# The additions of the last batch's probabilities, and the last four tiles, on VectorE in place of GpSimd

## What was changed

In the last batch the 16 additions into `sums` run on VectorE with a semaphore of their own (`late_sum`), and the three additions that finish each of the four tiles of the last chunk run on VectorE too (`last_step`, `last_done`). GpSimd keeps all the others. The order strings of TensorE, VectorE, ScalarE, GpSimd and SyncE are new from end to end; the last TensorE, VectorE and GpSimd lines are shown.

```diff
+LAST = TILE[1, NN - 1, 0]
...
     b, q = divmod(Q, NQ)
+    b = 0 if b == NB - 1 else b
...
 PE_ORDER = steps(
...
-    "z7SSY6SVSSl5SY1SSY7SY0SSVSSVSSVSSVSV5VVY2Y3Y5Y6J1JJJY7Y0z1l2Y5Y3Y6Y1Y0Y7Y2Y5"
+    "Y5SVSSz0SY1SY6SSl0SY7SSVSSVSSVSSVSSV1VVY5Y2Y3Y0J6JJJY7Y1z5l2Y3Y0Y6Y7Y1Y5Y2Y3"
...
 DVE_ORDER = (
...
-    "MGMGGGMGMGGGGGMMGGGGGGGGGGGGGGGGJCCCCzzzCzMBCCCmmmmmmmRCCCCCCCCDDDCCCCCCCCCCCCGGGGGGGGGGGGGGGGGGGGGGGGGGDDDC"
-    "CCCCCCCJzzzzmmmmmmmCCCCCCCCCCCCGGGGGGGGGGGGGGGGGGGGGGGGGGCCCCCCCCCCCCCCCC"
+    "DMMAAGGGGGGGGGGGGGAGGAGGGGGGGGGAMAAMGAGMCJMCBCCCCCCzzzRCzmmmmmCmmCCCCCCDDDCCCCCCCCACACCCACAACCCAAGAGGGGGGGGG"
+    "GGGGGGGGGGGGGGGGCCCCDDDCCCCCCCCJzzzzmmmmmmmCCCCGGGGGGGGGGGGGGGGGGGGGGGGGGCCCCCFCCFCFFCFCCCFFCFCCCFFFF"
...
 POOL_ORDER = (
...
-    "FFYAAAAAAAFAFFFFFYmmYYAAAAAAFAAmmFFFFFFFFFFFYFFFAAAAAAAAFFFFFFYFFFFFFmmFFFFFFFFFFFFFFFFFFFF"
+    "FFFYAAAAAAAFFFFFFYmmYYFFFFFFmmFFFFFYFFFFFFFFFFFFFFFFYFFFFFFmmFF"
...
+        def summing(b):
+            return late_sum if b == NB - 1 else sum_step
+
+        def wait_finished(engine, tile):
+            if tile >= LAST:
+                engine.wait_ge(last_done, tile - LAST + 1)
+            else:
+                need(engine, tile_done, tile + 1)
...
+            def finish_tile(f, n, t, i):                      # VectorE
+                tile = TILE[f, n, t]
+                pair, before = pair_sum[:, tile % 2], 2 * (tile - LAST)
+                if i == 0:
+                    dve.wait_ge(act_picked, (tile + 1) * HALF)
+                    dve.wait_ge(dve_picked, (tile + 1) * HALF)
+                    wait_finished(dve, tile - 2)
+                    V.tensor_tensor(pair, dve_sum[:, tile % NTB, 1:3], scaled[:, tile % NTB, 2:4], ALU.add)\
+                        .then_inc(last_step, 1)
+                elif i == 1:
+                    dve.wait_ge(last_step, before + 1)
+                    V.tensor_tensor(pair[:, 0], pair[:, 0], pair[:, 1], ALU.add).then_inc(last_step, 1)
+                else:
+                    dve.wait_ge(last_step, before + 2)
+                    V.tensor_tensor(x_out(f, n)[:, t, :], pair[:, 0], dve_sum[:, tile % NTB, 0], ALU.add)\
+                        .then_inc(last_done, 1)
+
+            def add_weights(b, q, j, pair):                   # VectorE
...
+                dve.wait_ge(p_ready, b * NS + QSTART[q] + weights_at(q, j)[2 * pair + 1][0] + 1)
...
+                if j > 1:
+                    dve.wait_ge(late_sum, sum_done(b, q, j, pair) - 2)
+                V.tensor_tensor(into, first if j == 1 else into, new, ALU.add).then_inc(late_sum, 1)
```

More of the change, by code:

```diff
@@ L184 @@
 PE_ORDER = steps(
[L185 to L194, removed]
@@ L195 @@
-    "6M0Y5Y1Y7Y6Y0Y5M1M7Y6Y0SM1V7SSVVSSQ5Y6SSY1SW0M7SSY5SR6VSM7SM0M5M1M6SVM7M0Q5M1M6VR7SM0SM5M1SM6SVSSM0M5M1SM6VS"
-    "SM7M0M5SM1SM6M7M0SM5SV1SVVSM6SM7M0M5SM1SV6M7M0SM5M1SJ7JSJSR0VM5JM1SVSVSM0M5M7SSM1M6M0SV5SSM7M1SM6SVSVSM0Vz7M"
-    "1M6M0SSM5M7Y1Sl6SSM0z5SSM7M0lSM5SY7M0M5SVVM0M5SSVJ0JJSSY5SJVSSY6SM0SY1SVSSY7SSR0Y5Y6V0VVSSY1SY7SY5SY6SSY0SY1"
-    "z7SSY6SVSSl5SY1SSY7SY0SSVSSVSSVSSVSV5VVY2Y3Y5Y6J1JJJY7Y0z1l2Y5Y3Y6Y1Y0Y7Y2Y5"
+    "X2PPL3X6Y7L2Y5PY6Y3Y7Y5Y6Y3Y7Y5Y6Y3Y2PY7Y5Y6UUx1Q3Q2K7W0X5Y6Y1L3Y2M0M7M5M0M7M5x0M7M5M0M7Q5M0Q7M0W5K0M7M5X7M0"
@@ new lines @@
+    "M5M7M0LM5M7M0M5R7M0Y5Y0M7M7M3M7R6Y1SY6SSM5Y7SSM5Y0SM1SM5SM1SM7SM5M6M1SV7M5M6M0SM1VM5M6M0M1SM5SVVSSM6M0M1SM7Y"
+    "5SY6x0SM1SM7M5M0M6M1V7M5M0M6M1VVM5R0VY6Y1Y5Y0M7Y6SSM1Q7M5J0Q6M1SJW5K7SX1SJSM6M5M7JVM1SM6M5SM0M7M1SM6VSM5M0SM"
+    "7SY1SSM6x5SSVSM0M7M6Q5SSM0VSL7SSM6M0M5SVR6SSM0M5M6SK0V5SSR6VVSSM0M6Q5SX0SSVSW6SSM5VSM5M0Y6SSM5LSSVSSM0M5SVSS"
+    "M0Y5SSVSSY0Y7M1M6SM0Y5SSV1SSR6VVSSM0M6M7SM5SM1M0SM6SJ7JSJM5M1SJV0SVM6M5M1SM7SM6VM5SM1SVSM7M6M5SM1M0M7SV6M5M1"
+    "M0SM7VM5M1M0VVz7M5Y1M0R6Y7Y5M0M6l1z7M0M5M6lM7M0Y5SY6M7SY0SJ7JSJM5SSVSSY6SM0SVJSY5SSM0M7M1M6SVSSM5M0Y7SSVY1SS"
@@ new lines @@
+    "M6M5M0SY7M6M5SVSY1x0SY6Y5SY0SV7VW1Q6K5VR1Q6Y5Y7X0Y1x5Y6M7M0M1SK5SM7M0SW1M7Y0L6M5M1SM7M0SM5SVSM1Q7SSQ0SVSSX5M"
+    "1M7SSVSM1LSSM7M5M0M1VSSM7Y5SSY0Y5VSSR1M0Y5Y7SSM0Y1SM6SY5M0M7V6VVY1M0M5R7Y6SSY7M1M0SY5M7SY6M1M0M7SSY5M1M6SY0Y"
+    "7SY1M5Y6J0M7JM5SJM1JSSV7VM6SM5M1SVM0M6VM5SY1Y0SY6SM7V5M1SM6M0SM7M1SVVVR6Y0Y7z1M5M6M0l7M1M5SSx6M0SM1SK6M5SSVM"
+    "0Q1M6z5M0M6SSM1M5lQ0SM6M1SVSM5M6SM1SM5VW6SM1SY0SSx5M1SSVSM6SM5M1M7SK6Y5SM1SM0SVR7SY6M1J5M0JM7JM1JM6M0Y7SSY1S"
+    "M5SY6SY0SSM5Y7Y6Y1Y5M0Y7Y6M1M0M5V7VVR1Q0Q5M6SW7SSM1Y6SM0M7SM5M1M0SSVVVR7SSM5Y1M0SM6M7M5SM0SM6VM1M7M5Y0SSM6M1"
@@ L199 @@
+    "VM7M5SM0SM6M1SM7SM5M0SV6VVSSM1M7M5M0SM6SM1M7SM5SV0SM6SJ1R7JJJM5SSM6VSSVVSSM7M1M5SM6SM0M7SM1SM5SM6V0VM7SM1M5S"
+    "M6M7SM1VM5M6SM7SVSSz1M5Sz6Sl0SlSSY1SY7SSVSSVSSVSSM5VSSVSSM6J5SJSJM6JY0M6Y1Y5Y6R0V7Y1Y0VVY5SSY6SY1SY0SY7SY6SS"
+    "Y5SVSSz0SY1SY6SSl0SY7SSVSSVSSVSSVSSV1VVY5Y2Y3Y0J6JJJY7Y1z5l2Y3Y0Y6Y7Y1Y5Y2Y3"
 )
 DVE_ORDER = (
-    "XXXXNNNNNNNXXXXNNNNNNNXXXXXXXXNNNNNNNGGGGGGGGGGGGGGGGGGGGGGGGGGGGGGGGGGGGCCGCGCGGGGGGGPPCCCCxGGCCCGGCxGCGCCC"
-    "GxCPCPCCxnnnnnnPnCxCCCCCCCXXXXPPCxCCCxQQKxnnnnnnnXXXXNNNNNNNMMMMMMMMMMMMQQMMKMMMMMGMGGGMGGGGMGGGMGGRGGGGGGGG"
@@ L203 @@
[L203 to L207, removed]
@@ L208 @@
-    "CCCCCRMMxDMxDDCCCCMMMMxnnnnnnMnQMQKMMMMMMGGMMMMMMMGGMGGMMBMMGGGGGGGMGMGGMGGGGGGGGGGCMCCCKMMMCCRJCCMMzMCCzCCz"
-    "zCCCCCCCCMMCCCCMDDDCCCQCMCCCCRMMMMMMMQMMMMMMRMMMMMMMMMMMMDDMDMMMMMMMBMRMJMzzzzmmDMMMmMmMDMmmmDMMMMDDMMMDMMMM"
-    "MGMGGGMGMGGGGGMMGGGGGGGGGGGGGGGGJCCCCzzzCzMBCCCmmmmmmmRCCCCCCCCDDDCCCCCCCCCCCCGGGGGGGGGGGGGGGGGGGGGGGGGGDDDC"
-    "CCCCCCCJzzzzmmmmmmmCCCCCCCCCCCCGGGGGGGGGGGGGGGGGGGGGGGGGGCCCCCCCCCCCCCCCC"
+    "XXXXNNNNNNNXXXXNNNNNNNXXXXXXXXNNNNNNNGGGGGGGGGGGGGGGGGGGGGGGGGGGGGGGGGGGGGCCCCGGGGPPGGGGCCCCxGGGCCCCGGxGCCCC"
@@ new lines @@
+    "GxCCCCxnnnnnnnCCCCxCCCXCXXPPXCPPCCCPxxQxQnnnnKnnnXXXXNNNNNNNMMMMMMMMMMMQMQMKMMMMMGGMGGMGGMGMGGGGGMGGGGRGGGGG"
+    "GGGMGGMCCCCCCCRCMxMCCMxCCCMCMCCMMMMxMMxXMXMMMnMnMnMnnnMnDMMMMMCCCCDBXXMMMMMMxDMMMMMRDCCCCDDCCCMCxCCCCMMQxMQx"
+    "nnnnnnnXKXXXMMJMMMMMMMMMMBMNNNMNNNNzzzzMMMMQMMMRMMMKRDMMDDQMMMMGGGGGGGGGGGGMMGGGGMGGGGGGGGGGCCCCCCCCMMMCRxCC"
+    "CxDDDMMMMMxMMMMJzzzzmmmmmmmMMMMMMMDMMMMMDMMMMDMMMMDBDMDMRCCCCMMxMMMnMMGCCCMGCnGnCGGCCCGMGGGxGGGGGxGGGMGGGGGG"
+    "GGJGzCCzCCMMMMnnMnnMzzCCCMMCMMMBCxCCCxnnCnnnCCnCnQKDDDCRCCCQCCCCMMMMMKMCCCCMMMMMMQMMQMGGGGGGGMMMGGGGGGGGMCGC"
@@ new lines @@
+    "CCGMGGGGGMGGRGCGCCCMCCCMCMMDDDCCRCCMMCCCCMMMxCMCxCCMMMMCCCCxCCMCCMMxnMnnJzzzznnnnmmmmmmmxMMMMMDMDCDCCCCCCCMx"
+    "MMMBMxMDRDDCCCCMMMMxnnnnnnnMMMKMMMQMMMGGGGGGMMMGMGGMMQMGGMGGGGGGGGMGGGGGGGMMMBMKCCCMCMRMMMMJMMzzzzCCCMCCCCCM"
+    "CCCCCCCCMCCCCMMMDDRDMQQMCMMMMMCCCRMMMMMMMMMCCMCCMMMMMMMMMMDMMMMMDDMMBMMRJMzzzzmmmmmmmMDDDMMMMMMMMMMMMMMMMMDD"
+    "DMMAAGGGGGGGGGGGGGAGGAGGGGGGGGGAMAAMGAGMCJMCBCCCCCCzzzRCzmmmmmCmmCCCCCCDDDCCCCCCCCACACCCACAACCCAAGAGGGGGGGGG"
+    "GGGGGGGGGGGGGGGGCCCCDDDCCCCCCCCJzzzzmmmmmmmCCCCGGGGGGGGGGGGGGGGGGGGGGGGGGCCCCCFCCFCFFCFCCCFFCFCCCFFFF"
@@ L212 @@
 )
 ACT_ORDER = (
[L214 to L218, removed]
@@ L219 @@
-    "CCEEOEEQEEECCCEEWECREEEQEEEEREEEEEEEEEEOEEEEEEEEREEOEEEEEEEEmmmEmEmmmmzOEEEEEzEEEElEEEEEECCCCEEECCCCEEEEEERm"
-    "mmmCCCCCCCCOEECECCCEECCEECCECCCEEEzEECElEEEEEEEEEEEEOCCCCCCCCCCCCCCCCmmmmCCCzClCCCCCCCCCCCCCCCC"
+    "NNNNXNNNPNPLXCCCCLPPCCCCCCCCCCCCCCCCCCCCPCCCCnnnnCCCCxNNNQNQKWXnnnnxNNNNQQWKXLRCCCCCCCCRECCEECCEECCEECECEECE"
+    "CCCEEEOEEnnnnEECCxCCEENNNNROCCCCCCCCEEQQEWKEXEEnnnnEEEEEEEExENNEENEQNEEEEEREEEKEREOEEEQEEEEXWEEEEELEEEEEEEEC"
+    "CCCCCECCEEEEERCCCCEOEEEEEEEEEEEmEmEmOEEmEmmmmEOzCRCCCCCCCzECECCEClEEEEEEECCCECEEEEECCCCEEEEEnnnnEExCNECCNCEE"
@@ L221 @@
+    "NCNCCCWQKCCCRnnnnCOQCCCCXNNxNNECCECKCEWEEEEEEEQEEQEXEEEELEECCCCEECCCCEREEECCCECECCCCORCECCEECCCECCEECCCECCEC"
+    "CCCCCCEEEnnnnEmEmmmOECECCECmmmmEEEROCCCCzEExEEKnnEEnQnzEEQlEEEEEEEWEExEEEECCCECKEEERECCCCEEECECECCEECCCCCCCC"
+    "CCCCCCCCROQQEWEEEEEEREECCCECEEEEEEEEEOEEEEEEEEREEEEOEEEEmEmEmEmmmmmEEEEEOEEzEzEEEElEEEEEEEEEEEEEEECCCCCCCCRC"
+    "CCCCCCCmmmOmEECECECCECCECCECEECCEEzCEECEECECEECEEEElEEEECCCCOCCCCCCCCCCCCmmmmzlCCCCCCCCCCCCCCCC"
 )
 POOL_ORDER = (
-    "NNNNNNFFFFFFFFFFFFFFFnnFFFFFFFFFnnNNFFFFFFFFFFFFnnFFFFYFFFFFFYFFAAAnnAAAAANNYAAAAAAAAFFFFFFYmmFFYFFFYFFFFnAn"
@@ L224 @@
-    "FAFAAAFFAFFAAFFFFFFFFFFFFnnFFFFFFYAAAAAAAAFFFFFFFFFYFFFFFFFFFFFFFFFnnmmYFFFFFFYFFFnnAAAAAAAAFFFFFFFFFFFFFFFF"
-    "FFYAAAAAAAFAFFFFFYmmYYAAAAAAFAAmmFFFFFFFFFFFYFFFAAAAAAAAFFFFFFYFFFFFFmmFFFFFFFFFFFFFFFFFFFFF"
+    "NNNNNNFFFFFFFFFFFFFFFnnFFFFFFFFFnnNNFFFFFFFFFFFFnnFFFYFFFYFFFFFFnnAAAAANAAANYAAAAAAAFAFFFFFFFFYmmYYFFFFFFFFF"
+    "AAAAAnnAFFFFAFFFAnFFFnFFYFFFFFFFFFAAAAAAAAFFFFFFFFFYFFFFFFFFFFFFFFFnnmmYFFFFFFYFFFnnAAAAAAAAFFFFFFFFFFFFFAFF"
+    "FFFYAAAAAAAFFFFFFYmmYYFFFFFFmmFFFFFYFFFFFFFFFFFFFFFFYFFFFFFmmFFF"
@@ L226 @@
 )
 SP_ORDER = (
-    "LLQQQKQKKQQQQQQQQKKKRRRRLRRLKKKQQQQQQRRRRQQQKKKQQQRRRRQQQQQQKKKRROQQQKKKQQQORRRRRRQQQQQKQKKKKKRROQQQRRRRQQQO"
+    "LLQQQQKKKQQQQQQQQKKKRRRRLRRLQQQQQQKKKRRQQQKKKRRQQQRRRRQQKKKQRRQQQOKKKQQQRRQQQORRRRKKKQQQQQQKKKRRORRQQQRRQQOQ"
     "RRRROOOO"
@@ L404, in macaron @@
         sum_step = sem("sum_step")
+        late_sum = sem("late_sum")
+        last_step = sem("last_step")
+        last_done = sem("last_done")
```

(32 more changed lines are left out.)

## The computation

```python
x = L0_attn_x
x = x + 0.5 * ffn(layernorm(x))
x = x + attn(layernorm(x))
x = x + 0.5 * ffn(layernorm(x))

def ffn(tokens):                       # all 8 products, weights 0 but for the top 2
    probs = softmax(tokens @ router_w.T + router_b)
    top_p, top_i = top_k(probs, 2)
    w = top_p / (sum(top_p) + EPS)
    return sum over the two k of w[k] * (tokens @ expert_weights[top_i[k]])

def attn(x):
    q = x @ wq;  k = (x @ wk_down) @ wk_up;  v = (x @ wv_down) @ wv_up
    probs = softmax(where(causal, q k^T * scale, min))
    return (probs @ v) @ wo
```

## Where the time went without the edit

| | before |
|---|---|
| median of 3 runs | 519.78 us (518.04 to 519.95) |
| the profiled execution's own time | 521.88 us |
| its span in the trace | 520.1 us |
| TensorE busy | 474.9 us (91%) |
| VectorE busy | 404.7 us (78%) |
| ScalarE busy | 335.3 us (64%) |
| GpSimd busy | 300.6 us (58%) |
| chain that ended last: PE, DVE, ACT, POOL | 75%, 11%, 4%, 3% |

### Its profile

How to read it: one execution, slowest core, us unless ns; L and a number is a source line. 1 busy time by engine, 2 the same in 40 slices (tenths; PEclk the granted TensorE clock), 3 DMA queues, 4 the chain that set the end, 5 groups by cost and what they waited for, 6 DMA issues and landing times.

```text
span 520.1 us, 9587 instructions
## 1 busy us (share of the span) xinstructions
PE 474.9 (91%) x3038; PEld 224.0 (43%) x3038; DVE 404.7 (78%) x1292; ACT 335.3 (64%) x747; POOL 300.6 (58%) x323
## 2 busy tenths in 40 slices
PE   1897979999599999999999999999999999999953
PEld 1533324544244353544444454544544545444431
DVE  6895798899955879988567899998858787864364
ACT  3455325848557785488687678576686568688533
POOL 4284004137835923299779343569569325989954
PEclk9899768999989999999999999999999999999978
DMA  7004120004001010004001100040110100000010
GB/s 203 8 21 98 39 38 21 1 2 96 2 1 47 8 26 1 1 3 77 22 23 25 53 2 2 1 77 1 38 32 2 52 3 1 2 21 2 3 40 20
DMA packets 21122, 14.48 MB, mean 28 GB/s; under 512 B 2952, under 2 KB 20944, under 8 KB 21072
## 3 DMA queue, kind: packets, MB, share of 16 engines
q1 hardware_dynamic: 21072, 13.88, 11.5%
HBM read 3.78 MB, written 2.10 MB: 11 GB/s over the span
## 4 chain that ended last, share of the span: by engine, by line
PE 75%; DVE 11%; issue 4%; ACT 4%; POOL 3%; DMA 1%; SPq 1%; POOLq 0%; ACTq 0%; DVEq 0%
PE bank L1118 17%; PE bank L1209 13%; PE bank L1164 12%; PE bank L1187 12%; PE bank L1214 5%; PE bank L1135 3%; PE bank L1231 3%; PE bank L1192 3%; PE bank L1107 2%; DVE diff L829 2%; PE bank L1128 2%; DVE masked L930 2%; ACT scaled L690 1%; DMA x<-in_L_attn_x 1%; DVE bank L866 1%
## 5 line engine op out<-in xcount | busy, mean ns | idle before, releaser
L725 ACT ACTIVATE prob<-bank,exp_scale 128x512 f32<-128x512 f32 x288 | 187.9, 690 | 62.7 <-PE bank L1192 42.7
L1118 PE MATMUL bank<-we,xT 128*128 128x512 f32 x256 | 131.8, 629 | 2.6 <-DVE m_fin L930 1.2
L612 POOL TENSOR_TENSOR sums<-sums,prob 128x1024 f32<-128x1024 f32 x48 | 111.9, 2361 | 4.1 <-ACT prob L725 4.0
L1164 PE MATMUL bank<-k_stack,q_stack 96*128 96x512 f16 (+3 forms) x384 | 99.3, 339 | 11.2 <-DVE m_part L930 5.9
L1187 PE MATMUL bank<-q_stack,k_stack 98*128 98x512 f16 (+3 forms) x384 | 103.8, 329 | 1.0 <-ACT prob L725 0.8
L690 ACT ACTIVATE scaled<-bank,gate 128x128 f32<-128x128 f32 x256 | 74.5, 373 | 43.8 <-POOL x L590 14.9
L583 POOL TENSOR_TENSOR pair_sum<-dve_sum,scaled 128x256 f32<-128x256 f32 x64 | 46.5, 727 | 94.8 <-DVE dve_sum L914 88.2
L934 DVE TENSOR_REDUCE m_part<-bank 128x1 f32<-128x512 f32 x128 | 82.9, 677 | 9.5 <-PE bank L1164 8.9
L930 DVE CUSTOM_DVE_ANT_0 masked<-bank,mask_qk 128x384 f32<-128x384 f32 (+1 forms) x128 | 75.2, 616 | 16.0 <-PE bank L1164 14.9
L1209 PE MATMUL bank<-prob,v_lat 128*32 128x512 f32 (+3 forms) x768 | 82.1, 500 | 0.3 <-ACT prob L725 0.3
L1187 PEld LDWEIGHTS bank<-q_stack,k_stack 98*128 98x128 f16 x384 | 34.5, 99 | 75.3 <-ACT prob L725 43.3
(11 more groups left out here) (117 smaller groups left out, 567.4 us busy)
## 6 DMA issues: line engine op xcount, KB each, us to landing
q_stack<-q_hi SPq DMA_DIRECT2D x32, 128.0 KB, 3.4
x<-in_L_attn_x SPq DMA_DIRECT2D x8, 256.0 KB, 3.2
q_stack<-q_lo SPq DMA_DIRECT2D x16, 128.0 KB, 3.3
out_x<-x SPq DMA_DIRECT2D x8, 256.0 KB, 2.3
k_stack<-k_hi SPq DMA_DIRECT2D x16, 64.0 KB, 2.7
we<-in_L_ffn_expert_weights SPq DMA_DIRECT2D x1, 512.0 KB, 4.2
x<-in_L_attn_wq SPq DMA_DIRECT2D x1, 512.0 KB, 6.0
x<-in_L_attn_wo SPq DMA_DIRECT2D x1, 512.0 KB, 7.2
```

Of the source, the lines that this page charges most:

```text
L612: nc.gpsimd.tensor_tensor(into, first if j == 1 else into, new, ALU.add).then_inc(sum_step, 1)
L725: nc.scalar.activation(prob[:, n % NP, :], bank[ST + n % NST][:], ACT.Exp, scale=exp_scale[:, 0:1]).then_inc(p_ready, 1)
L1118: mm(into[:], x_part(2 * f, n, t * P, (t + 1) * P), we[:, cols(half)], start=True, stop=True).then_inc(y_done, 1)
L1164: last = mm(into[:, n * w:(n + 1) * w], q_stack[0:MROW, c, g * NR + r, (i % TC) * P:(i % TC + 1) * P], k_stack[0:MROW, b % 2, g, k:k + w], ...
```

## A guess before measuring

The prediction took TensorE to carry most of the chain, with GpSimd steering the last batch. It summed 2.4 + 1 + 0.5 to about 3.9 us, kept 3.4, and forecast 516.4 us, range 510.5 to 522.0.

## Timing with the edit

The kernel now needs 1.1% less time.

The changed kernel took 513.10 us (median of 18 runs, 510.49 to 518.08) beside 519.51 us before (18 runs, 517.67 to 524.10). The ratio, which leaves out runs that fell in a slower state of the chip, is 0.989 with a 95% interval of 0.9857 to 0.9923: 1.1% faster, 4.0 to 7.4 us by the interval. The profiled execution of after took 510.49 us, 2.6 us under its median, while that of before took 521.88 us, 2.4 us over its own, so the two spans lie further apart (11.4 us) than the kernels do.

A forecast was written before the change was run, and what follows sets the result against it.

The forecast's parts named there:

- GpSimd steers the last batch; shrinking two stretched additions takes 2.4 us off the chain: Last batch: VectorE additions of 1.39 and 1.43 us beside GpSimd's should shrink to about 0.2 us, saving 2.4 us.
- Tiles finished sooner, 1 us: Last batch: with 16 additions off GpSimd, steps finishing tiles queue less, worth perhaps 1 us more.
- 1.2 us for an addition on VectorE: Last batch: each moved addition estimated at 1.2 us on VectorE, from 0.69 us for 128x512, some 19 us in all.
- The end, 0.5 us sooner: From the last gate on: VectorE takes 1.85 us a tile but saves the last hand-over, perhaps 0.5 us sooner.
- The strongest way to the other side: VectorE overfull, 2.9 us lost: 440 to 460 us: eight additions overfill VectorE, holding TensorE back 2.9 us; end near 522.7 us; slower by over 0.5%: 0.20.
- The new orders can come out either way: First 430 us: all orders are laid anew, could gain or lose; so 3.4 of about 3.9 us kept.
- a term of 3.4 us: Last batch: taking the 16 additions off GpSimd, priced at 2.4 + 1 = 3.4 us.

## Review

### Why the time was right and the reason wrong

The measured cause: the kernel is faster because the orders of the batches ahead of the last one were laid anew, not because of the work that moved to VectorE. With the new orders ahead of the last batch, and the last batch as before with all additions on GpSimd, the kernel took 514.77 us beside 521.35 for before (ratio 0.9897, 0.9831 to 0.9962). With the old orders there and the last batch new, additions and tiles on VectorE, it took 520.31 us (0.998, 0.9933 to 1.0027).

Most of what the new orders won lies in one place, the stretch between the first batch's second and third denominators. There small VectorE steps stand still behind GpSimd's additions (1.13, 2.25 and 2.06 us for steps that take 0.15 to 0.17 us alone), a maximum waits behind them, and TensorE idles 5.13 us; afterwards its granted clock averages 0.71 over 10 us. With the first batch's additions left out, old orders kept, the idling and the lower clock were gone and the kernel took 509.02 us instead of 518.29. In the new order the maximum stands behind two such steps and not three, TensorE idles 2.47 us, and idling and clock together cost about 4.1 us in this stretch in place of 9.95. These 5.9 us are read off the traces; no run moved that one step alone.

From the first batch's first denominator to the end, the profile of after is 7.8 us shorter than that of before. Of the other 1.9 us, 1.1 came behind the last denominator, and some 1 us is TensorE work that the new orders do ahead of the first (351 matmuls there for 345). Whether that was won or only moved stays open, as the time up to that point varies by 6 us between profiles with unchanged orders.

Point by point:

- *GpSimd steers the last batch; shrinking two stretched additions takes 2.4 us off the chain.* This is the step that failed. They shrank as forecast, 1.39 to 0.17 us and 1.43 to 0.36, but the last batch, from the third batch's last denominator to its own, took 80.4 us instead of 79.8. TensorE waited 0.47 us in it before and 0.34 after, so there was no such time to win. With the last batch's additions left out altogether it took 79.4 us, and the kernel was no faster (521.41 us beside 518.29). A step on the chain of waits was taken at its full length, while TensorE was busy in 10.00 of 10 us on both sides; the prediction saw that and used it only as a cap.
- *Tiles finished sooner, 1 us.* No trace of it, for the same reason.
- *1.2 us for an addition on VectorE.* Right: 1.22 us, from 0.69 us for half the width.
- *The end, 0.5 us sooner.* The mechanism was right and the size near: with the last four tiles put back on GpSimd the end, from the last denominator on, took 31.66 us, with VectorE 30.93, so 0.7 us.
- *The strongest way to the other side: VectorE overfull, 2.9 us lost.* It was nearly full (9.61 of 10 us from 440 to 450), but it did not hold TensorE back: 0.34 us of waiting in the whole last batch.
- *The new orders can come out either way*, priced at 0.5 us less gain. They carried the gain: 6.6 us in the kernel that had them alone. That the forecast of 516.4 us lay near 513.1 was luck: a term of 3.4 us that was worth nothing stood in for one that was not looked at.

### What to carry to other kernels

When a change relays a long order, split it before explaining it: new orders with old engines, and old orders with new engines. Read a stretched instruction by what TensorE does meanwhile: small VectorE steps stood still behind GpSimd's additions in the first batch and in the last, but leaving the additions out won 9.95 us of the profile in the first, where TensorE ran dry and its clock fell, and 0.4 us in the last, where it had other work queued. Cut two traces at points that both must pass; the total of one profiled execution mixes in a start-up that here varied by 6 us with unchanged orders. Between these points compare TensorE's waits and clock, not the lengths alone: here a stretch that was 2.9 us shorter had won 5.9 us and taken in 3 us of other work.

### What the runs showed of the hardware

In the kernel before, a VectorE step on 8 elements a partition ended within 0.1 us of the end of a GpSimd addition, three times in a row, and took 1.13, 2.25 and 2.06 us for 0.15 to 0.17 without the additions. A reduction beside the same additions took its usual 0.17 us, and a step that reads PSUM its usual 0.68. The Trainium skill, "SBUF — State Buffer", section "Who interferes with whom", says that a VectorE instruction with two SBUF inputs and a GpSimd instruction that reads SBUF block each other whole, that tensor_scalar can do so too, and that tensor_reduce never does on this chip. The trace agrees with each (2.25, 2.06 and 0.17 us).

It seems to work the other way round too. In after, where VectorE made the additions of the last batch, the second of GpSimd's three additions that finish a tile, of 128x128, took 750 ns on average in 420 to 480 us (six took 0.45 or 0.46 us, and three, with additions of VectorE under way, 1.32 to 1.38); it took 457 ns in before over the whole span. The groups of after in that stretch (line, engine, operation, tiles, count, busy us, mean ns, idle before):

```profile
L960 DVE TENSOR_TENSOR sums<-sums,prob 128x1024 f32<-128x1024 f32 x12 | 14.8, 1244 | 0.5 <-ACT prob L740 0.5
...
L602 POOL TENSOR_TENSOR pair_sum<-pair_sum 128x128 f32<-128x128 f32 x9 | 6.8, 750 | 0.7
```

An idle TensorE was paid for twice: after the 5.13 us wait its granted clock averaged 0.71 over the next 10 us, and without the wait it was 1.00. After the shorter wait of the new orders it was not the same each time: in the profile of after, 2.47 us of idling were followed by 0.50 from 136 to 138 us, while in a kernel with the same orders up to the last batch 2.46 us, up to 137.66, were followed by 1.00 from 138 to 148 us.
